# Attention values and softmax sums as four 32-column tiles of the array, two key chunks together

**Profiler page.** The page is one execution under the profiler, slowest core; times in us unless marked ns, Lnnn a source line. Parts: engine busy times, 40 slices in busy tenths (PEclk is TensorE's granted clock), DMA queues, the critical chain, the costliest instruction groups (busy, mean ns, idle before and its releaser), DMA issues.

```text
span 1888.2 us, 21287 instructions; the slowest of 8 cores (1854.4 to 1888.2 us)
## 1 busy us (share of the span) xinstructions
PE 1629.6 (86%) x7464; PEld 545.5 (29%) x7464; DVE 1131.2 (60%) x2069; ACT 1397.8 (74%) x1369; POOL 173.9 (9%) x249
## 2 busy tenths in 40 slices
PE   0686935699999989768899999999999999999956
PEld 0332412133333323212233333333333333333322
DVE  4766749786566455443778725744844744664476
ACT  0244835699999899699877888888888888888522
POOL 1110010101000001000111000100100100100001
PEclk9987968799999999899999999999999999999978
DMA  8895463545142426945635524433442442353012
GB/s 159 162 109 69 26 95 106 154 124 98 62 103 100 77 80 104 134 131 162 165 80 167 147 100 129 113 114 112 121 157 80 132 147 84 127 148 97 18 23 90
DMA packets 175509, 207.92 MB, mean 110 GB/s; under 512 B 119984, under 2 KB 129200, under 8 KB 175408
## 3 DMA queue, kind: packets, MB, share of 16 engines
q1 hardware_dynamic: 154976, 144.24, 29.3%
q0 software_dynamic: 20432, 62.33, 16.8%
HBM read 142.75 MB, written 49.41 MB: 102 GB/s over the span
## 4 chain that ended last, share of the span: by engine, by line
PE 69%; DMA 10%; DVE 9%; ACT 9%; issue 1%; POOL 0%; SPq 0%; DVEq 0%; ACTq 0%; POOLq 0%
PE p_fil L481 24%; PE psc L837 15%; PE p_att L865 15%; PE p_att L869 10%; DMA s_v<-v_st 5%; ACT pt L853 4%; PE psc L481 2%; DMA xn_fm<-xn_tm 2%; DVE w L521 1%; DVE a_st L397 1%; PE p_fil L716 1%; ACT w L691 1%; PE p_att L481 1%; DMA s_k<-w 1%; ACT bh L688 1%
## 5 line engine op out<-in xcount | busy, mean ns | idle before, releaser
L853 ACT ACTIVATE pt<-psc 128x1024 bf16<-128x1024 f32 x1024 | 1018.9, 1030 | 205.2 <-PE psc L841 196.7
L837 PE MATMUL psc<-qsl,ksl 64*128 64x512 bf16 x1024 | 396.5, 390 | 55.5 <-ACT pt L853 38.6
L865 PE MATMUL p_att<-pt,vsl 128*128 128x512 bf16 x1024 | 401.9, 392 | 6.7 <-ACT pt L853 6.4
L841 PE MATMUL psc<-qsl,ksl 64*128 64x512 bf16 x1024 | 397.8, 392 | 0.0
L869 PE MATMUL p_att<-pt,vsl 128*128 128x512 bf16 x1024 | 393.6, 384 | 0.0
L837 PEld LDWEIGHTS psc<-qsl,ksl 64*128 64x128 bf16 x1024 | 93.7, 93 | 487.7 <-issue 487.7
L481 PE MATMUL p_fil<-xn_fm,w 128*128 128x512 bf16 x776 | 195.2, 389 | 12.8 <-DVE v_st L575 10.6
L865 PEld LDWEIGHTS p_att<-pt,vsl 128*128 128x128 bf16 x1024 | 98.7, 96 | 225.4 <-issue 204.7
L922 DVE CAST af<-p_att 65x512 bf16<-65x512 f32 x128 | 82.1, 681 | 118.7 <-PE p_att L869 118.5
L481 PE MATMUL p_fil<-c_xk,w 128*128 128x512 bf16 x456 | 135.8, 383 | 0.0
L1023 POOL TENSOR_TENSOR c_sm<-c_sm,cst 128x1 f32<-128x1 f32 x96 | 63.7, 664 | 745.5 <-DVE c_sm L1021 731.0
(11 more groups left out here) (157 smaller groups left out, 1813.0 us busy)
## 6 DMA issues: line engine op xcount, KB each, us to landing
vsl<-s_v SPq DMA_DIRECT2D x63, 520.0 KB, 5.4
ksl<-s_k SPq DMA_DIRECT2D x63, 512.0 KB, 4.3
xa<-x SPq DMA_DIRECT2D x32, 512.0 KB, 5.6
c_x<-x SPq DMA_DIRECT2D x32, 512.0 KB, 6.0
out<-c_x POOLq DMA_DIRECT2D x32, 512.0 KB, 3.1
s_v<-v_st POOLq DMA_DIRECT2D x32, 260.0 KB, 16.3
s_k<-w POOLq DMA_DIRECT2D x8, 1024.0 KB, 7.1
s_q<-w POOLq DMA_DIRECT2D x8, 1024.0 KB, 5.6
```

Source lines behind the costliest of these rows:

```text
L837: T(lambda t: t.matmul(reg[:, 0:512], ksl[sl][0:64, c * 128:(c + 1) * 128], qsl[sl][0:64, :], start=True, stop=True, skip_group_check=True ...
L841: tok = T(lambda t: t.matmul(reg[:, 512:1024], ksl[sl][64:128, c * 128:(c + 1) * 128], qsl[sl][64:128, :], start=True, stop=True, skip_gro ...
L853: B["exp"][g] = S(lambda s: s.activation(pt[g % NPT][:], psc[g % 2][:], AF.Exp, scale=0.125), [B["q"][g], B["pvg"].get(g - NPT, A["pt_free ...
L865: T(lambda t: t.matmul(p_att[0][:, :], vsl[sl][:, c * 130:c * 130 + 128], po[:, 0:512], start=(c == 0), stop=(c == 15), skip_group_check=T ...
```

**Starting point.**

| | before |
|---|---|
| time, median of 3 (lowest to highest) | 1886.99 us (1881.0 to 1888.87) |
| the profiled execution: time; span of its slowest core | 1889.72 us; 1888.2 us |
| TensorE (PE) busy | 1629.6 us, 86% |
| ScalarE (ACT) busy | 1397.8 us, 74% |
| VectorE (DVE) busy | 1131.2 us, 60% |
| exponentials (L853), 1024 of them | 1018.9 us, 1030 ns each |
| value matmuls (L865 and L869), 2 x 1024 | 401.9 + 393.6 us |
| score matmuls (L837 and L841), 2 x 1024 | 396.5 + 397.8 us |
| chain that ended last: PE; its part in L865 and L869 | 69%; 15% and 10% of the span |
| chain that ended last: value stores (s_v<-v_st) | 5% of the span |
| value stores, 32 of 260 KB each | 16.3 us from issue to landing |

**Computes.**

```python
# x: 16 sequences x 2048 tokens x 1024; 16 heads of 64
h = layernorm(x)
Q = poincare_fully_connected(h, z_q, b_q)
K = poincare_fully_connected(h, z_k, b_k)
V = h @ w_v.T + b_v
scores = einsum("bhqd,bhkd->bhqk", Qh, Kh) / sqrt(64)
probs = softmax(scores, axis=-1)
x = x + layernorm(merge_heads(einsum("bhqk,bhkd->bhqd", probs, Vh)))
h = layernorm(x)
prev = h shifted by one token
xr, xk = mu_r * h + (1 - mu_r) * prev, mu_k * h + (1 - mu_k) * prev
x = x + layernorm(sigmoid(xr @ W_r) * (square(relu(xk @ W_k)) @ W_v))
```

**Change tried.** The two value matmuls of a chunk become four matmuls of 32 columns, each with its own 32 partitions of one PSUM bank. The softmax sums no longer come from a column of ones among the values: a second bank collects them by matmuls with 32 columns of ones, four for two chunks, one for each head and chunk. Value and sum matmuls of two chunks are issued together. At the end of a head pair VectorE copies both banks, four matmuls with a selector of two columns turn the sums around, and a reciprocal is taken per pair. One transpose of 128 rows takes the place of two of 80. The values lie without the ones columns, and are stored two chunks at a time from two buffers. The loads of the feed-forward weights are put into the schedule 25 modelled us later, and the scheduler counts 0.1 us for each change of tile shape.

```diff
-    s_v = [nc.dram_tensor("s_v%d" % s, [NCH, 128, NKC * 130], BF16,
+    s_v = [nc.dram_tensor("s_v%d" % s, [NCH, 128, SEQ], BF16,
...
-    vsl = [sb("vsl%d" % i, NKC * 130 + 64, BF16) for i in range(2)]
+    vsl = [sb("vsl%d" % i, SEQ, BF16) for i in range(2)]
     pt = [sb("pt%d" % i, 1024, BF16) for i in range(NPT)]
-    af = [sb("af%d" % i, QB, BF16) for i in range(4)]
-    attn_tm = sb("attn_tm", 4 * NH * HROW, BF16)
-    rc = sb("rc", 4 * NH, F32)
+    af = [sb("af%d" % i, QB, BF16) for i in range(2)]
+    dsb = [sb("dsb%d" % i, QB, BF16) for i in range(2)]
+    sel = sb("sel", 2, BF16)
+    attn_tm = sb("attn_tm", 4 * D, BF16)
+    rc = [sb("rc%d" % i, 4 * NH, F32) for i in range(2)]
...
-    p_att = [es.enter_context(nc.psum_tensor("p_att%d" % i, [128, 512], F32))
-             for i in range(2)]
+
+    p_att = es.enter_context(nc.psum_tensor("p_att", [128, 512], F32))
+
+    p_den = es.enter_context(nc.psum_tensor("p_den", [128, 512], F32))
...
-    def T(fn, waits=(), inc=0, d=0.217):
+    tiles = {"now": "full"}
+
+    def T(fn, waits=(), inc=0, d=0.217, tile="full"):
+
+        if tiles["now"] != tile:
+            tiles["now"] = tile
+            p.busy["t"] += PE_TURN
         return p.emit("t", fn, waits, "t", inc, d)
...
+    tk_sel = V(lambda v: v.memset(sel[:], 0.0))
+    for h in range(2):
+        tk_sel = V(lambda v, h=h: v.memset(
+            sel[h * 64:(h + 1) * 64, h:h + 1], 1.0 / 32), [tk_sel])
...
+    v_st = [sb("v_st%d" % i, 2 * D, BF16, es_a) for i in range(2)]
...
-            j = (b * 4 + tt) % 3
-            tk = []
-            while A["v_busy"][j]:
-                yield 0.2
-            A["v_busy"][j] = True
+            j = (tt // 2) % 2
+            if tt % 2 == 0:
+                tk = []
+                while A["v_busy"][j]:
+                    yield 0.2
+                A["v_busy"][j] = True
...
-        vv = v_st[j][:].rearrange("p (h x) -> p h x", x=65)
         yield p.till(tok)
-        dst = vv[:, hf * 8:(hf + 1) * 8, 0:64]
-        src = banks[bi].rearrange("p (h x) -> p h x", x=64)
+        dst = v_st[j][:].rearrange("p (a k x) -> p a k x", k=2, x=128)[
+            :, hf * 4:(hf + 1) * 4, kc % 2:kc % 2 + 1, :].squeeze(2)
+        src = banks[bi].rearrange("p (a x) -> p a x", x=128)
...
-        if len(tk) < 2:
+        if len(tk) < 4:
             return
         A["v_free"][j] = dma("g", lambda g: g.dma_start(
-            out=s_v[s][:, :, kc * 130:(kc + 1) * 130].rearrange(
+            out=s_v[s][:, :, kc // 2 * 256:(kc // 2 + 1) * 256].rearrange(
                 "a p x -> p a x"),
-            in_=v_st[j][:].rearrange("p (a x) -> p a x", x=130)),
+            in_=v_st[j][:].rearrange("p (a x) -> p a x", x=256)),
             "vst%d" % j, tk, 8.0)
...
-                n = ["wkT", "wrT", "wfT"][slot]
-                W[n] = load_w(slot, n, [("t", p.cnt["t"])])
+                M.add(next_weight(["wkT", "wrT", "wfT"][slot], slot,
+                                  ("t", p.cnt["t"])), 25.0)
+
+    def next_weight(n, slot, last):
+
+        W[n] = load_w(slot, n, [last])
+        yield 0.0
...
-            skip_group_check=True), wt, 0, 0.2)
+            skip_group_check=True), wt, 0, 0.11, "rows")
         tok = T(lambda t: t.matmul(
             reg[:, 512:1024], ksl[sl][64:128, c * 128:(c + 1) * 128],
             qsl[sl][64:128, :], start=True, stop=True,
-            skip_group_check=True), (), 1, 0.21)
+            skip_group_check=True), (), 1, 0.11, "rows")
...
-    def emit_pv(g):
-        i, c = divmod(g, 16)
+    def emit_pv(i, j):
+
+
         sl = i % 2
-
-        wt = [B["exp"][g], B["ld"][i][2][min(c + 1, 15) // 4]]
-        if c == 0:
+        chunks = (2 * j, 2 * j + 1)
+        gs = [i * 16 + c for c in chunks]
+        wt = [B["exp"][gs[1]], B["ld"][i][2][chunks[1] // 4]]
+        if j == 0:
             wt += B["evac"].get(i - 1, [bank_free[6], bank_free[7]])
-        po = pt[g % NPT]
-        T(lambda t: t.matmul(
-            p_att[0][:, :], vsl[sl][:, c * 130:c * 130 + 128],
-            po[:, 0:512], start=(c == 0), stop=(c == 15),
-            skip_group_check=True), wt)
-        tok = T(lambda t: t.matmul(
-            p_att[1][:, :], vsl[sl][:, c * 130 + 65:c * 130 + 193],
-            po[:, 512:1024], start=(c == 0), stop=(c == 15),
-            skip_group_check=True), (), 1)
-        B["pvg"][g] = tok
-        if c == 15:
+        for c, g in zip(chunks, gs):
+            for k in range(4):
+                T(lambda t, c=c, g=g, k=k: t.matmul(
+                    p_att[k * 32:(k + 1) * 32, :],
+                    vsl[sl][:, c * 128 + k * 32:c * 128 + (k + 1) * 32],
+                    pt[g % NPT][:, (k // 2) * 512:(k // 2 + 1) * 512],
+                    start=(c == 0), stop=(c == 15),
+                    skip_group_check=True), wt, 0, 0.055, "cols")
+                wt = ()
+        for k in range(4):
+            tok = T(lambda t, k=k, g=gs[k % 2]: t.matmul(
+                p_den[k * 32:(k + 1) * 32, :], ones_bf[:, 0:32],
+                pt[g % NPT][:, (k // 2) * 512:(k // 2 + 1) * 512],
+                start=(j == 0), stop=(j == 7),
+                skip_group_check=True), [tk_c[1]], 1 if k == 3 else 0,
+                0.055, "cols")
+        for g in gs:
+            B["pvg"][g] = tok
+        if j == 7:
             B["pv"][i] = tok
 
-    PVPOS = [3 + 0.8 * c for c in range(16)]
+    PVPOS = [3 + 12 / 7 * j for j in range(8)]
...
-                while done < 16 and PVPOS[done] <= c + 1e-6:
-                    emit_pv(i * 16 + done)
+                while done < 8 and PVPOS[done] <= c + 1e-6:
+                    emit_pv(i, done)
                     done += 1
...
+        k = i % 2
+        rcb = rc[qb % 2][:].rearrange("p (t h) -> p t h", t=4)
+        tt3 = attn_tm[:].rearrange("p (t d) -> p t d", t=4)
         yield p.till(B["pv"][i])
-        ev = []
-        tt3 = attn_tm[:].rearrange("p (t h x) -> p t h x", t=4, h=NH)
-        for h in range(2):
-            k = (i % 2) * 2 + h
-            a = af[k]
-            ev.append(V(lambda v, h=h, a=a: v.tensor_copy(
-                a[0:65, :], p_att[h][0:65, :]),
-                [B["pv"][i], B["af_free"][k], tk_afpad], 0.68))
-        B["evac"][i] = ev
+        e0 = V(lambda v: v.tensor_copy(dsb[k][:], p_den[:, :]),
+               [B["pv"][i], B["dsb_free"][k]], 0.69)
+        e1 = V(lambda v: v.tensor_copy(af[k][:], p_att[:, :]),
+               [B["pv"][i], B["af_free"][k]], 0.69)
+        yield p.till(e0)
+        tok = None
+        for tt in range(4):
+            tok = T(lambda t, tt=tt: t.matmul(
+                p_den[:, tt * 2:tt * 2 + 2],
+                dsb[k][:, tt * 128:(tt + 1) * 128], sel[:], start=True,
+                stop=True, skip_group_check=True), [e0, tk_sel],
+                1 if tt == 3 else 0, 0.06)
+        B["dsb_free"][k] = tok
+        yield p.till(tok)
+        e2 = V(lambda v: v.reciprocal(
+            rcb[:, :, pr * 2:pr * 2 + 2],
+            p_den[:, 0:8].rearrange("p (t h) -> p t h", t=4)),
+            [tok, B["rc_free"].get(qb % 2)], 0.15)
+        B["evac"][i] = [e1, e2]
+        B["rcp"] = e2
         while pr == 0 and qb + s > 0 and ((s, qb - 1) if qb else
                                           (s - 1, NQB - 1)) \
                 not in B["att_done"]:
             yield 0.2
-        for h in range(2):
-            k = (i % 2) * 2 + h
-            head = pr * 2 + h
-            B["af_free"][k] = dma(
-                "y", lambda y, a=af[k], head=head: y.dma_start_transpose(
-                    tt3[:, :, head:head + 1, :].squeeze(2), a[0:HROW, :]),
-                "af%d" % k,
-                [ev[h], B["attn_free"] if pr == 0 else None], 2.5, 1.2)
+        B["af_free"][k] = dma(
+            "y", lambda y: y.dma_start_transpose(
+                tt3[:, :, pr * 128:(pr + 1) * 128], af[k][:]),
+            "af%d" % k, [e1, B["attn_free"] if pr == 0 else None], 2.5, 1.2)
         if pr == 7:
             B["blk"][(s, qb)] = list(B["af_free"])
...
-            M.add(b_norm(s, qb))
-
-    def b_norm(s, qb):
+            M.add(b_norm(s, qb, e2))
+
+    def b_norm(s, qb, tr):
 
         yield p.till(*B["blk"][(s, qb)])
-        tt3 = attn_tm[:].rearrange("p (t h x) -> p t h x", t=4, h=NH)
-        t1 = V(lambda v: v.reciprocal(
-            rc[:].rearrange("p (t h) -> p t h", t=4),
-            tt3[:, :, :, 64:65].squeeze(3)),
-            B["blk"][(s, qb)] + [B["attn_free"]], 0.56)
         for tt in range(4):
             j = tt % 2
             to = C["att"][tt] if (s, qb) == LAST else att_st[j]
+            while (s, qb) == LAST and (C["att_n"][tt] < len(order_c) - 1 or
+                                       C["att_busy"][tt]):
+                yield 0.2
             fr = C["att_free"][tt] if (s, qb) == LAST else B["ast_free"][j]
-            while (s, qb) == LAST and C["att_busy"][tt]:
-                yield 0.2
             yield from dve()
             tn = V(lambda v, tt=tt, to=to: v.tensor_tensor(
```

(60 more changed lines are left out.)

**Effect.** Faster: a run takes 4.0% less time than it did.

The changed kernel takes 1811.01 us (median of 4 runs, 1807.02 to 1811.64), against 1887.02 us (median of 4) before on the same chip: a ratio of 0.9598, with a 95% interval of 0.9573 to 0.9624, or 76 us less. The profiled execution took 1807.02 us, with a span of 1805.5 us on its slowest core. On another chip the kernel before took 1866.91 us and the changed one 1806.02 us, a ratio of 0.9676 (0.9647 to 0.9706). In some executions of the later runs one die ran at a lower clock; the ratios leave these out.

What follows compares the result with a forecast made beforehand. TensorE was taken to bound mid-attention; 75 to 110 us saved there, less early-stage loss, 20 us of tiny matmuls and more waits, plus some microseconds from stores, gave net about 55 us less: 1832 us, between 1790 and 1880.

Steps and rivals of the forecast that it cites:

- The stores: Start and chain of waits: wider value stores may give back some microseconds of the 5% they hold in the chain.
- The narrow matmuls side by side: Attention values: twelve narrow matmuls, four at a time, take 0.64 us at best, 0.70 allowed, instead of 0.85 per two chunks.
- narrow weight loads that cost 0.1 us for each group: Slower case: loads not hidden, values take 0.94 us per two chunks, kernel about 1950 us; chance of slower 0.10.
- The changes of shape stay near four per two chunks: Attention on TensorE: some score pairs need no change, filler behind narrow tiles adds one; each change costs about 0.10 us.
- the 0.15 to 0.21 that were foretold: Attention where TensorE is the limit: us saved per two chunks, or 75 to 110 us over 512 of them.
- The first stage: Early attention: TensorE busy only 267.23 of 315 us from 285 to 600 us, so part of the gain is lost.
- The tiny matmuls of a head pair: Each of 64 head pairs: four added tiny matmuls and their weight loads cost 0.3 us, 20 us in all.
- the additional waits that were expected between TensorE and ScalarE: Attention: ScalarE's floor of 1.03 us per chunk comes within 10%, so more waits fall between the two; no separate size.

**Why the prediction was right, and where its terms were off.**

The time was foretold at 1832 us, 55 us less, between 1790 and 1880, and is 1811 us, 76 us less. The direction and the range held; the split was off, and that the middle of the range came this near is partly luck: the narrow tiles gave less than was foretold and the stores more. The main cause is double. The narrow value matmuls shorten the attention from chunk 400 to its end from 763.7 to 727.9 us on the slowest core, on two chips alike. And value stores that no longer write pieces of 260 bytes let the first exponential start at 239.7 us instead of 277.2 (238.4 instead of 263.5 on another chip).

**The stores: the term that was mis-sized.** The prediction gave wider value stores "some microseconds". The first exponential came 25 to 37 us earlier instead, which is more than the 21 us by which the time fell below the forecast. The share of the chain said it: 5% of the span is over 90 us of stores that something waits for. The chain shows that values could not be copied out of PSUM while three buffers were still being stored, and that the first queries were finished behind these copies. With only the stores changed, in the kernel before, a store lands in 4.9 us, the first exponential comes at 239.6 us, and the time falls by some 16 us (ratio 0.9912, 0.9884 to 0.994). With the changed kernel's stores put back to one chunk, but without the ones columns, it starts as early (240.0 us), for 256-byte pieces land in 3.2 us. With one chunk and two unused columns more, pieces of 260 bytes, stores take 14.6 us, the first exponential comes at 258.0 us, and the kernel takes 1840.89 us where the changed one takes 1806.02 on the same chip. So for the early start it was enough to drop the ones columns or to join two chunks, either of them, and the narrow tiles had no part in it. Of the 35 us between the last two times the start holds 20; some 12 us went with one-chunk stores of 256-byte pieces too (two of its three executions took 1817.3 and 1817.78 us, the third 1837.62, where the changed kernel with its weight loads queued at once took 1804.78 on that chip).

The two gains do not simply add. The narrow tiles with pieces of 260 bytes left in are worth some 24 us (ratio 0.9869, 0.9852 to 0.9887), the stores without the tiles 16 us, and both together 61 us (0.9676) on the chip of the 24. With either alone the eight cores took 724.6 to 734.7 us for chunks 0 to 400, and in the kernel before 708.6 to 724.6 on the chip of the 24; why was not tried.

**The narrow matmuls side by side: right.** The middle half of the groups of four starts 0.216 to 0.226 us behind the group before, close to the pace of one full matmul (0.216 us), so twelve take 0.66 us; 0.64 was the best case and 0.70 was allowed. What would have made the kernel slower by the prediction, narrow weight loads that cost 0.1 us for each group, did not come. The Trainium skill, TensorE: Matmul & The Clock Gate, Part 3, gives a measured speedup of 2.38 times for three tiles of 32 columns. The trace, with groups of four issued back to back, shows four at little more than the price of one.

**"The changes of shape stay near four per two chunks": wrong.** Counted in the order of the instructions, chunks 500 to 900 have 775 changes before and 915 after, 3.9 and 4.6 per two chunks. The prediction set the pairs of scores that need none against the filler that adds one; filler stands behind the narrow tiles in most places (161 of 200 there). A change costs 0.10 us in the timeline: 0.31 to 0.32 us from start to start instead of 0.216. The Trainium skill, TensorEngine Tiling (Array Packing), Key Properties, says that changing the tiling mode drains TensorE. The timeline agrees that a change costs time; it does not show an empty array, since the ends of matmuls in it are modelled.

**The sum for a stretch nearly closes.** For the 400 chunks from 500 to 900, with 0.216 us for a full matmul, a pair of scores or a group of four, 0.104 for a change of shape (0.32 less 0.216) and 0.025 for a tiny matmul:

| us | before | after |
|---|---|---|
| 400 pairs of scores | 86.4 | 86.4 |
| values and sums (800 full; 600 groups of four) | 172.8 | 129.6 |
| filler (659; 657) | 142.3 | 141.9 |
| changes of shape (775; 915) | 80.6 | 95.2 |
| 100 tiny matmuls | | 2.5 |
| sum | 482.1 | 455.6 |
| measured | 485.0 | 462.3 |

By the sum narrow tiles take 43.2 us off, and the changes of shape give back 14.6: 28.6 us, or 0.14 per two chunks. Measured are 22.7 us, or 0.11 per two chunks, under the 0.15 to 0.21 that were foretold; 2.5 of the difference are the tiny matmuls, and some 4 us the sum does not explain. A run that kept filler out between narrow tiles and scores had 792 changes in this stretch but was no faster over all than the changed kernel (1802.76 us, beside 1804.78 on that chip with the weight loads queued at once), and its filler fell behind and was done later; so the price of a change rests on the timeline and this sum, and no run has isolated it. Nor did a run issue full value matmuls of two chunks together, so what the joining does without narrow tiles is not known.

**The first stage: right, and more so.** The prediction took something off because TensorE is not the limit early in attention. Chunks 0 to 400 took 730.0 and then 722.5 us, on the other chip 724.6 and 724.0, no more apart than cores of one execution are: nearly all of the gain is lost there. TensorE is busy for 262.90 of the 315 us from 285 to 600 us after the change, with 33 matmuls missing from the trace (some 7 us), and ScalarE for 277.77. Chunks 300 to 400, where the feed-forward part takes over, even take longer (126.9 us, then 134.4). What limits these chunks was not tried.

**Two smaller terms.** The tiny matmuls of a head pair, which turn its softmax sums around, were put at 0.3 us, 20 us in all; four starts 0.025 us apart, with no change of shape where filler stands beside them, make 0.1 us, some 6 in all. And the additional waits that were expected between TensorE and ScalarE did not come: from 1200 to 1600 us ScalarE waited 57.3 us for scores in 330 chunks before and 49.9 in 346 after.

**The delay of the feed-forward weight loads** is no part of it: with the loads queued at once, the changed kernel took 1804.78 us (ratio 0.9652, 0.9615 to 0.969).

**What to carry to other kernels.**

Read the start of a kernel from the chain by itself: a store that holds 5% of the chain can be worth nearly as much as a rewrite of the inner loop (alone, 16 us beside 24 here), and most of it is gained before the loop begins. When matmuls are made narrower to run side by side, count the changes of tile shape in the order in which the instructions are issued; here, by the sum above, a third of what the narrow tiles saved went back into them. A side effect of a change, here a row that lost its odd columns, needs a run of its own before the gain is put down to the change's purpose.

**What the hardware showed that was not expected.**

The length of a piece in a store to HBM mattered by its exact bytes, not by being short. The mean time of a value-store packet from 185 to 270 us, on the slowest core of each trace:

| pieces | kernel | bytes in a packet | ns |
|---|---|---|---|
| 260 bytes | before | 4160 | 1239 |
| 260 bytes | before, other chip | 4160 | 1039 |
| 260 bytes | changed, one-chunk stores, two unused columns | 4160 | 751 |
| 520 bytes | before, two-chunk stores | 4160 | 221 |
| 256 bytes | changed, one-chunk stores | 4096 | 272 |
| 512 bytes | changed | 4096 | 221 |

The 520-byte pieces also lie at steps that are no multiple of 256 bytes, so such a step alone does not explain it (on the other cores their packets took up to 413 ns). Shortness does not either, for packets of 256-byte pieces took a quarter more than those of 512, and packets of 260-byte pieces three to six times as much; what it is about 260 bytes stays open. The slow stores also vary: on the eight cores of one execution of the kernel before the median store landed in 8.2 to 16.1 us, and on the other chip in 6.0 to 13.7. The changed kernel's stores landed in 3.8 us on every core of both. The time is that of the slowest core, so the spread of the slow stores is part of what they cost.
